# A three-layer graph network on one core: the waits ahead of the third support are written in another order, and four edits of the start-up

## Chip, cores and metric

The kernel runs on one core of one Trainium2 chip. The metric is the device time of one execution in microseconds (us); below, all times are in us unless ns is written. Three runs of the kernel before gave a median of 415.91 (414.12 to 416.34).

## What is computed

For each of 16 graphs with 512 nodes and 256 features, three graph convolutions, a residual and a LayerNorm:

```python
def _gcn_layer(x, adj, W, b):
    support = jnp.einsum('bnf,fh->bnh', x, W)
    return jnp.einsum('bnm,bmh->bnh', adj, support) + b
h = relu(_gcn_layer(x, adj, W1, b1))
h = relu(_gcn_layer(h, adj, W2, b2))
out = _layernorm(x + _gcn_layer(h, adj, W3, b3))     # x (16, 512, 256), adj (16, 512, 512), float32
```

## The kernel before

Every matrix product is done in three passes of TensorE: each operand is split into a rounded part (`_hi`, made by ScalarE or VectorE) and the rest (`_lo`, made by VectorE or GpSimd), and `three_passes` issues hi x hi, hi x lo and lo x hi into one accumulator. In the program each of these is a weight load (PEld in the profile) and a matmul (PE).

TensorE's program for one graph b has six stages: `aggregate` (adj x, 24 matmuls of 512 columns), `dense1` (times W1, 12 of 512), `support2` (times W2, 24 of 256), `hidden2` (adj times that, 24 of 512), `support3` (times W3, 24 of 256) and `output` (adj times that, 48 of 256). They are written out by hand so that graph b and graph b + 1 alternate: `step(r, u)` is `aggregate(b+1)`, `hidden2(b)`, `dense1(b+1)`, a wait, `support3(b)`, `support2(b+1)`, `output(b)`. The engines wait for each other through named semaphores. `h2_lo_ready` counts the halves of `h2T_lo` that VectorE has made, and `support3` waits for the first half, and twelve matmuls into its 24 for the second.

The wait between `dense1` and `support3` is for TensorE's own work: `h1_near_end` is raised by the last but one matmul of `dense1` (line 323). Here it is called the holding wait.

Graph b = 3r + u. Graphs 0 to 11 are run by a hardware loop of ROUNDS = 4 rounds with u = 0, 1, 2 written out inside it, where waits compare with registers; steps 12 and 13 follow the loop with constants, and then comes a last piece with the same hand-over from `dense1` to `support3` for b = 14. So `dense1` hands over to a held `support3` 15 times, four of them with u = 0 in the loop. The last graph's `support3` has no holding wait.

At the start, SyncE's queue issues the loads of graph 0 in pairs (a block of 128 columns of adj, a tile of 128 rows of x), then W1, W2, adj of graph 1 in one piece (line 221), biases, x of graph 1, and the rest. TensorE first runs `keep_warm`, seven matmuls of a tile of zeros that VectorE sets (line 741), then turns (transposes) a block and aggregates a tile in alternation (`aggregate_first`), then turns half of adj of graph 1 (`turn_second`) ahead of `dense1(0)`.

Of the kernel before, what the change touches and what calls it, by code (L numbers as in the profile page):

```python
# [34 lines left out]
P = 128  # L35
SLOTS = 3
SQ = 32
BANK = 512
EPS = 1e-5
WARM_UP = 7  # L40
DMA = 16

ALU = mybir.AluOpType
# [6 lines left out]
def gcn_resnorm(nc, x, adj, W1, b1, W2, b2, W3, b3, out):  # L50
    B, N, F = x.shape
    MT = N // P
# [7 lines left out]
    x_dram = x.rearrange("b (t p) f -> b p t f", p=P)  # L60
# [7 lines left out]
    with ExitStack() as ctx:  # L68
        def sb(name, shape, dt=F32):
            return ctx.enter_context(nc.sbuf_tensor(name, shape, dt))  # L70

        def bank(name):
            return ctx.enter_context(nc.psum_tensor(name, [P, BANK], F32))

        def sem(name):
            return ctx.enter_context(nc.semaphore(name))


        ident = sb("ident", [P, P])
        zeros = sb("zeros", [P, BANK], mybir.dt.bfloat16)  # L80
        w_raw = sb("w_raw", [P, 3, FT, F])
        w_hi = sb("w_hi", [P, 3, FT, F], F32R)
        w_lo = sb("w_lo", [P, 3, FT, F], F32R)
# [4 lines left out]
        x_rows = [sb(f"x_rows{s}", [P, MT, F]) for s in range(SLOTS)]  # L88
# [11 lines left out]
        h2T_hi = sb("h2T_hi", [P, FT, N], F32R)  # L100
        h2T_lo = sb("h2T_lo", [P, FT, N], F32R)
# [18 lines left out]
        acc_a = [bank(f"acc_a{k}") for k in range(2)]  # L120
# [12 lines left out]
        x_loaded = [sem(f"x_loaded{s}") for s in range(SLOTS)]  # L133
        x_tile_loaded = [sem(f"x_tile_loaded{t}") for t in range(MT - 1)]
# [1 line left out]
        bias_loaded, b3_loaded = sem("bias_loaded"), sem("b3_loaded")  # L136
        stored = [sem(f"stored{s}") for s in range(SLOTS)]
        const_set = sem("const_set")
        ident_ready, zeros_ready = sem("ident_ready"), sem("zeros_ready")
        w_hi_ready, w_lo_ready = sem("w_hi_ready"), sem("w_lo_ready")  # L140
        x_hi_ready, x_lo_ready = sem("x_hi_ready"), sem("x_lo_ready")

# [7 lines left out]
        h2_done, s3_done, y_done = sem("h2_done"), sem("s3_done"), sem("y_done")  # L150
# [5 lines left out]
        h2_hi_ready, h2_lo_ready = sem("h2_hi_ready"), sem("h2_lo_ready")  # L156
# [9 lines left out]
        def graph(r, u):  # L166

            return r * SLOTS + u
# [13 lines left out]
        def _(sp):  # L182
# [9 lines left out]
            def load_w(n, w):  # L192
                sp.dma_start(w_raw[:, n], w.rearrange("(t p) h -> p t h", p=P)).then_inc(w_loaded[n], DMA)
# [18 lines left out]
                    load_x(r, u + SLOTS)  # L212

            first_adj = adj_dram[0].rearrange("t p m -> p t m")
            for k, loaded in enumerate(x_tile_loaded + x_loaded[:1]):
                cols = slice(k * P, (k + 1) * P)
                sp.dma_start(adj_raw[0][:, :, cols], first_adj[:, :, cols]).then_inc(block_loaded[k], DMA)
                sp.dma_start(x_rows[0][:, k], x_dram[0, :, k]).then_inc(loaded, DMA)  # L218
            load_w(0, W1)
            load_w(1, W2)  # L220
            sp.dma_start(adj_raw[1][:], adj_dram[1].rearrange("t p m -> p t m")).then_inc(second_loaded, DMA)
# [95 lines left out]
        def _(pe):  # L317
            def three_passes(acc, st_hi, st_lo, mv_hi, mv_lo, start, stop, near_end=None):
# [4 lines left out]
                    mm.then_inc(near_end, 1)  # L323
                return nc.tensor.matmul(acc, st_lo, mv_hi, start=False, stop=stop)  # L324

            def keep_warm(times):

                for _ in range(times):
                    nc.tensor.matmul(acc_a[0][:], zeros[:, :P], zeros[:], start=True, stop=True)

            def turn_block(k):

                pe.wait_ge(block_loaded[k], DMA)
                for j in range(MT):
                    mm = nc.tensor.transpose(first_turned[k][:, j * P:(j + 1) * P],
                                             adj_raw[0][:, j, k * P:(k + 1) * P], ident[:])
                mm.then_inc(turn_done, 1)
# [27 lines left out]
            def aggregate(r, u):  # L365

                s, c = u % SLOTS, graph(r, u)
                pe.wait_ge(x_lo_ready, c + 1)
                for k in range(MT):
                    aggregate_tile(s, c, k)  # L370

            def aggregate_first():

                turn_block(0)
                for k in range(MT):
                    if k < MT - 1:
                        turn_block(k + 1)
                        pe.wait_ge(x_tile_lo_ready, k + 1)
                    else:
                        pe.wait_ge(x_lo_ready, 1)  # L380
                    aggregate_tile(0, 0, k)

            def dense1(r, u):

                c = graph(r, u)
                for h in range(FT):
                    cols = slice(h * P, (h + 1) * P)
                    for k in range(FT):
                        if h == 0:
                            pe.wait_ge(ax_lo_ready, 2 * c + k + 1)  # L390
                        mm = three_passes(acc_c[h][:], w_hi[:, 0, k, cols], w_lo[:, 0, k, cols],
                                          axT_hi[:, k], axT_lo[:, k], k == 0, k == FT - 1,
                                          h1_near_end if h == k == FT - 1 else None)
                    mm.then_inc(h1_done, 1)

            BY_K = [(m, k) for k in range(FT) for m in range(MT)]
            BY_BANK = [(h * PER_BANK + m, k) for h in range(HALVES) for k in range(FT) for m in range(PER_BANK)]

            def support(acc, hT_hi, hT_lo, layer, lo_ready, done, c, order):

                for i, (m, k) in enumerate(order):
                    half, at, cols = m // PER_BANK, m % PER_BANK * F, slice(m * P, (m + 1) * P)
                    if m == 0:
                        pe.wait_ge(lo_ready, 2 * c + k + 1)
                    first = all(n // PER_BANK != half for n, _ in order[:i])
                    last = all(n // PER_BANK != half for n, _ in order[i + 1:])
                    mm = three_passes(acc[half][:, at:at + F], hT_hi[:, k, cols], hT_lo[:, k, cols],
                                      w_hi[:, layer, k], w_lo[:, layer, k], first, last)
                    if last:
                        mm.then_inc(done, 1)  # L410
# [2 lines left out]

                support(acc_b, h1T_hi, h1T_lo, 1, h1_lo_ready, s2_done, graph(r, u), BY_K)

            def support3(r, u, order):

                pe.wait_ge(w_lo_ready, 3)
                support(acc_a, h2T_hi, h2T_lo, 2, h2_lo_ready, s3_done, graph(r, u), order)

            def hidden2(r, u, near_end=None):
                s, b = u % SLOTS, graph(r, u)
# [39 lines left out]
            def step(r, u):  # L462
                aggregate(r, u + 1)
                hidden2(r, u)
                dense1(r, u + 1)

                pe.wait_ge(h1_near_end, graph(r, u + 1) + 1)
                support3(r, u, BY_K)
                support2(r, u + 1)
                output(r, u, HALF_PARTS)  # L470

            pe.wait_ge(zeros_ready, 1)
            keep_warm(WARM_UP)
            pe.wait_ge(ident_ready, 1)
            aggregate_first()
            turn_second(0)
            turn_second(1)
# [12 lines left out]
            aggregate(0, B - 1)  # L492
            hidden2(0, B - 2)
            dense1(0, B - 1)
            pe.wait_ge(h1_near_end, B)
            support3(0, B - 2, BY_K)
            support2(0, B - 1)
            output(0, B - 2, HALF_PARTS[:1])
            hidden2(0, B - 1, h2_near_end)
# [7 lines left out]
        def _(act):  # L507
# [45 lines left out]
            def step(r, u, ahead, turning):  # L553
# [12 lines left out]
                if turning:  # L566
                    hi_of_turn(r, u + 2, 2)
                    hi_of_turn(r, u + 2, 3)

            for k in range(MT):  # L570
                hi_of_turn(0, 0, k)
            def hi_of_w(n):
# [41 lines left out]
        def _(dve):  # L614
# [123 lines left out]
                add(r, u, HALF_PARTS)  # L738
                scale(r, u, HALF_PARTS, mean)

            nc.vector.memset(zeros[:], 0.0).then_inc(zeros_ready, 1)
            def lo_of_w(n):
                if n == 1:
                    dve.wait_ge(w_loaded[n], DMA)
# [62 lines left out]
```

## Time and profile before

| | |
|---|---|
| median of 3 runs | 415.91 (414.12 to 416.34) |
| time of the profiled execution | 414.4 |
| its span, first to last instruction | 412.6 |
| TensorE (PE) busy | 404.3, 98% of the span |
| VectorE, ScalarE, GpSimd busy | 312.1 (76%), 181.5 (44%), 102.2 (25%) |
| mean granted clock of TensorE | 0.998 |

The profiled execution's time has 1.8 beside its span. Line numbers (L320) are those of the kernel before. A row of the timeline gives the start, the duration, the engine, the line, what is written from what, and in brackets the idle time ahead of it and what ended that.

### The profile page before, as it was taken

The numbers are of one execution on the slowest core, as the hardware profiler recorded it, in microseconds if no ns is written. First come the engines' busy times: TensorE is split into PE (matmuls) and PEld (weight loads), VectorE is DVE, ScalarE is ACT, GpSimd is POOL, SyncE is SP. The second block draws the span as 40 slices with busy tenths as digits, with TensorE's granted clock in tenths as the row PEclk, the third lists the DMA queues.
The fourth block names the chain that finished last, engine by engine and source line by source line (L and its number), as shares of the span: only waits on it lengthen the run. The fifth ranks groups of instructions, "written<-read, shape, count | busy, mean of one in ns | idle before, by whom it ended". The sixth has DMA issues, their size and how long they took to land.

```text
span 412.6 us, 6977 instructions
## 1 busy us (share of the span) xinstructions
PE 404.3 (98%) x2535; PEld 359.7 (87%) x2535; DVE 312.1 (76%) x649; ACT 181.5 (44%) x301; POOL 102.2 (25%) x77
## 2 busy tenths in 40 slices
PE   8999999999999999999999999999999999999994
PEld 5789989898898989989898898989989898898984
DVE  3765978869687795978869787795978869787545
ACT  3646163361725427163361725426163361725343
POOL 3222302323112232302323122232202323124012
PEclk9999999999999999999999999999999999999999
DMA  8984062260804417061260804418053260201003
GB/s 235 215 165 74 26 143 37 92 112 29 170 4 129 75 51 153 25 147 31 91 112 25 173 5 128 76 51 153 23 129 53 94 112 30 72 2 51 2 2 102
DMA packets 137341, 35.06 MB, mean 85 GB/s; under 512 B 117104, under 2 KB 136816, under 8 KB 137328
## 3 DMA queue, kind: packets, MB, share of 16 engines
q1 hardware_dynamic: 137184, 34.74, 38.3%
q8 instruction: 9, 0.15, 0.2%
q10 hardware_dynamic: 144, 0.13, 0.1%
q14 instruction: 4, 0.03, 0.0%
HBM read 26.48 MB, written 8.39 MB: 85 GB/s over the span
## 4 chain that ended last, share of the span: by engine, by line
PE 94%; DVE 2%; DMA 2%; SPq 1%; issue 0%; POOL 0%; DVEq 0%
PE acc_b L320 11%; PE acc_b L321 11%; PE acc_b L324 11%; PE acc_c L320 10%; PE acc_c L324 10%; PE acc_c L321 10%; PE acc_a L320 5%; PE acc_a L355 5%; PE acc_a L321 5%; PE acc_a L324 5%; PE acc_a L354 5%; PE acc_a L358 5%; DMA adj_raw<-in_adj 2%; SPq L218 0%; PE turned L344 0%; DVE stats L704 0%
## 5 line engine op out<-in xcount | busy, mean ns | idle before, releaser
L263 POOL TENSOR_TENSOR x_lo<-x_rows,x_hi 128x1024 fp32r<-128x1024 f32 x15 | 36.1, 2408 | 156.7 <-DVE x_hi L664 156.7
L320 PE MATMUL acc_c<-s_hi,adjT_hi 128*128 128x256 f32 x248 | 68.9, 278 | 0.3 <-DVE s_lo L637 0.3
L324 PE MATMUL acc_c<-s_hi,adjT_lo 128*128 128x256 f32 x248 | 68.8, 277 | 0.0
L321 PE MATMUL acc_c<-s_lo,adjT_hi 128*128 128x256 f32 x248 | 68.7, 277 | 0.0
L523 ACT ACTIVATE axT_hi<-acc_a 128x512 fp32r<-128x512 f32 x32 | 19.1, 598 | 105.7 <-PE acc_a L324 104.4
L516 ACT ACTIVATE adjT_hi<-turned 128x512 fp32r<-128x512 f32 x62 | 36.8, 599 | 52.8 <-DVE turned L620 48.5
L278 POOL TENSOR_TENSOR rstd<-var_eps,minus_half 128x2 f32<-128x2 f32 x30 | 22.3, 743 | 136.1 <-DVE var_eps L692 136.1
L718 DVE TENSOR_SCALAR y<-y,mean,rstd 128x256 f32<-128x256 f32 x56 | 50.3, 939 | 4.2 <-POOL rstd L278 3.3
L321 PE MATMUL acc_b<-adjT_lo,s_hi 128*128 128x512 f32 x128 | 49.8, 389 | 0.0
L320 PE MATMUL acc_b<-adjT_hi,s_hi 128*128 128x512 f32 x128 | 49.8, 389 | 0.0
L324 PE MATMUL acc_b<-adjT_hi,s_lo 128*128 128x512 f32 x128 | 49.8, 389 | 0.0
L320 PEld LDWEIGHTS acc_c<-s_hi,adjT_hi 128*128 128x128 f32 x248 | 46.5, 188 | 0.7 <-issue 0.4
L321 PEld LDWEIGHTS acc_c<-s_lo,adjT_hi 128*128 128x128 f32 x248 | 46.6, 188 | 0.0
L324 PEld LDWEIGHTS acc_c<-s_hi,adjT_lo 128*128 128x128 f32 x248 | 46.5, 188 | 0.0
L626 DVE TENSOR_TENSOR adjT_lo<-turned,adjT_hi 128x512 fp32r<-128x512 f32 x62 | 40.1, 687 | 4.4 <-ACT adjT_hi L516 2.4
L637 DVE TENSOR_TENSOR h2T_lo<-acc_b,h2T_hi 128x512 fp32r<-128x512 f32 x32 | 22.1, 691 | 26.5 <-ACT h2T_hi L532 26.5
L270 POOL TENSOR_TENSOR x_rows<-x_rows,b_rows 128x1024 f32<-128x1024 f32 x16 | 38.3, 2397 | 1.6 <-DMA b_rows<-in_b 1.6
L637 DVE TENSOR_TENSOR h1T_lo<-acc_c,h1T_hi 128x512 fp32r<-128x512 f32 x32 | 22.1, 692 | 21.3 <-ACT h1T_hi L532 21.3
L637 DVE TENSOR_TENSOR s_lo<-acc_b,s_hi 128x512 fp32r<-128x512 f32 x32 | 22.0, 692 | 21.1 <-ACT s_hi L523 21.0
L354 PE MATMUL acc_a<-adjT_hi,x_hi 128*128 128x512 f32 x96 | 37.7, 393 | 0.0
L355 PE MATMUL acc_a<-adjT_hi,x_lo 128*128 128x512 f32 x96 | 37.6, 391 | 0.0
L320 PE MATMUL acc_a<-w_hi,h2T_hi 128*128 128x256 f32 x128 | 37.0, 289 | 0.0
(90 smaller groups left out, 975.7 us busy)
## 6 DMA issues: line engine op xcount, KB each, us to landing
adj_raw<-in_adj SPq DMA_DIRECT2D x60, 256.0 KB, 4.5
out_y<-y SPq DMA_DIRECT2D x31, 256.0 KB, 2.2
x_rows<-in_x SPq DMA_DIRECT2D x15, 512.0 KB, 3.6
adj_raw<-in_adj SPq DMA_DIRECT2D x1, 1024.0 KB, 7.8
w_raw<-in_W SPq DMA_DIRECT2D x3, 256.0 KB, 5.2
x_rows<-in_x SPq DMA_DIRECT2D x4, 128.0 KB, 4.2
b_rows<-in_b SPq DMA_DIRECT2D x1, 512.0 KB, 11.0
out_y<-y ACTq DMA_DIRECT2D x1, 128.0 KB, 2.7
```

The lines of the kernel that those rows point to most:

```text
L263: nc.gpsimd.tensor_tensor(x_lo[:], x_rows[s][:], x_hi[:].bitcast(F32), ALU.subtract).then_inc(x_lo_ready, 1)
L270: nc.gpsimd.tensor_tensor(x_rows[s][:], x_rows[s][:], b3_rows[:], ALU.add).then_inc(x_biased, 1)
L278: nc.gpsimd.tensor_tensor(rstd[:, mine], var_eps[:, mine], minus_half[:, :len(tiles)], ALU.pow).then_inc(rstd_ready, 1)
L320: nc.tensor.matmul(acc, st_hi, mv_hi, start=start, stop=False)
L321: mm = nc.tensor.matmul(acc, st_hi, mv_lo, start=False, stop=False)
L324: return nc.tensor.matmul(acc, st_lo, mv_hi, start=False, stop=stop)
L354: nc.tensor.matmul(acc[:], hi, adjT_hi[s][:, k], start=k == 0, stop=False)
L355: nc.tensor.matmul(acc[:], lo, adjT_hi[s][:, k], start=False, stop=False)
L516: nc.scalar.activation(adjT_hi[u % SLOTS][:, k], source[:], ACT.Copy).then_inc(adjT_hi_ready, 1)
L626: nc.vector.tensor_tensor(adjT_lo[s][:, k], source[:], adjT_hi[s][:, k].bitcast(F32), ALU.subtract).then_inc(adjT_lo_ready, 1)
L637: nc.vector.tensor_tensor(lo[half], acc[half][:], hi[half].bitcast(F32), ALU.subtract).then_inc(lo_ready, 1)
L718: last = nc.vector.tensor_scalar(y[s][:, n], y[s][:, n], mean[:, n:n + 1], rstd[:, n:n + 1], ALU.subtract, ALU.mult)
```

## The change

Ahead of `support3` the waits are now written in this order: for the third weights (`w_lo_ready`), for both halves of `h2T_lo` together, and then the holding wait. `support3(..., True)` itself waits for nothing more. The last graph's `support3` is as before. At the start, x tile 0 is issued by ScalarE's queue and no longer by SyncE's; SyncE issues block 3 ahead of x tile 2; block 3 is turned right behind block 2, ahead of the aggregation of tile 1; and `keep_warm` runs eight matmuls of a constant of ones that exists before the engines start, so VectorE's memset of zeros and the wait for it are gone.

```diff
-WARM_UP = 7
+WARM_UP = 8
-            for k, loaded in enumerate(x_tile_loaded + x_loaded[:1]):
+            def load_block(k):
                 cols = slice(k * P, (k + 1) * P)
                 sp.dma_start(adj_raw[0][:, :, cols], first_adj[:, :, cols]).then_inc(block_loaded[k], DMA)
-                sp.dma_start(x_rows[0][:, k], x_dram[0, :, k]).then_inc(loaded, DMA)
+
+            def load_x_tile(t):
+                sp.dma_start(x_rows[0][:, t], x_dram[0, :, t]).then_inc((x_tile_loaded + x_loaded[:1])[t], DMA)
+
+            load_block(0)
+            load_block(1)
+            load_x_tile(1)
+            load_block(2)
+            load_block(3)
+            load_x_tile(2)
+            load_x_tile(3)
...
+            ones = nc.const_aps.tensor(1.0, (P, BANK), mybir.dt.bfloat16)
+
             def keep_warm(times):
                 for _ in range(times):
-                    nc.tensor.matmul(acc_a[0][:], zeros[:, :P], zeros[:], start=True, stop=True)
+                    nc.tensor.matmul(acc_a[0][:], ones[:, :P], ones, start=True, stop=True)
...
                 turn_block(0)
                 for k in range(MT):
                     if k < MT - 1:
-                        turn_block(k + 1)
+                        if k < MT - 2:
+                            turn_block(k + 1)
+                        if k == 1:
+                            turn_block(k + 2)
...
-                    if m == 0:
+                    if m == 0 and lo_ready is not None:
                         pe.wait_ge(lo_ready, 2 * c + k + 1)
...
-            def support3(r, u, order):
+            def support3(r, u, order, waited=False):

-                pe.wait_ge(w_lo_ready, 3)
-                support(acc_a, h2T_hi, h2T_lo, 2, h2_lo_ready, s3_done, graph(r, u), order)
+                if not waited:
+                    pe.wait_ge(w_lo_ready, 3)
+                support(acc_a, h2T_hi, h2T_lo, 2, None if waited else h2_lo_ready, s3_done, graph(r, u), order)
...
                 dense1(r, u + 1)
+                pe.wait_ge(w_lo_ready, 3)
+                pe.wait_ge(h2_lo_ready, 2 * graph(r, u) + 2)
                 pe.wait_ge(h1_near_end, graph(r, u + 1) + 1)
-                support3(r, u, BY_K)
+                support3(r, u, BY_K, True)
...
+            act.dma_start(x_rows[0][:, 0], x_dram[0, :, 0]).then_inc(x_tile_loaded[0], DMA)
             for k in range(MT):
                 hi_of_turn(0, 0, k)
...
-            nc.vector.memset(zeros[:], 0.0).then_inc(zeros_ready, 1)
```

How the waits stand in the built program can be seen in TensorE's order. First the kernel before, u = 0 in the loop: the end of `dense1` (accumulator acc_c) and the start of `support3` (acc_a). In brackets are the semaphores waited for, in the order of the instructions that carry them; the last one is carried by the row's own instruction (for a matmul, by its weight load), those ahead of it by instructions of the sequencer that only wait.

```order
L321 MATMUL acc_c<-axT_lo,w_hi 128x512
L324 MATMUL acc_c<-axT_hi,w_lo 128x512
L404 REGISTER_ALU [waits w_lo_ready,h1_near_end]
L320 MATMUL acc_a<-w_hi,h2T_hi 128x256 [waits h2_lo_ready]
L321 MATMUL acc_a<-w_lo,h2T_hi 128x256
```

The holding wait is on a register instruction between the two stages. The same place for u = 1, which u = 2, the steps behind the loop and b = 14 share, in the kernel before:

```order
L321 MATMUL acc_c<-axT_lo,w_hi 128x512
L324 MATMUL acc_c<-axT_hi,w_lo 128x512
L320 MATMUL acc_a<-w_hi,h2T_hi 128x256 [waits h2_lo_ready,w_lo_ready,h1_near_end]
L321 MATMUL acc_a<-w_lo,h2T_hi 128x256
L324 MATMUL acc_a<-w_hi,h2T_lo 128x256
```

Here the first weight load of `support3` carries the holding wait itself. The changed kernel, the same place, alike for all 15 hand-overs (L329, L330 and L333 are the three lines of `three_passes` there):

```order
L330 MATMUL acc_c<-axT_lo,w_hi 128x512
L333 MATMUL acc_c<-axT_hi,w_lo 128x512
L329 MATMUL acc_a<-w_hi,h2T_hi 128x256 [waits h1_near_end,h2_lo_ready,w_lo_ready]
L330 MATMUL acc_a<-w_lo,h2T_hi 128x256
L333 MATMUL acc_a<-w_hi,h2T_lo 128x256
```

The register instruction is gone, and the holding wait has moved from the weight load (11 places) or the register instruction (4) to an instruction that only waits, with `h2_lo_ready`, in front of the load; the load now carries `w_lo_ready`. The second place is SyncE's queue at the start, before:

```order
L217 DMA adj_raw<-in_adj 128x4x128
L218 DMA x_rows<-in_x 128x256
L217 DMA adj_raw<-in_adj 128x4x128
L218 DMA x_rows<-in_x 128x256
L217 DMA adj_raw<-in_adj 128x4x128
L218 DMA x_rows<-in_x 128x256
L217 DMA adj_raw<-in_adj 128x4x128
L218 DMA x_rows<-in_x 128x256
L193 DMA w_raw<-in_W 128x2x256 x2
L221 DMA adj_raw<-in_adj 128x4x512
```

and in the changed kernel:

```order
L216 DMA adj_raw<-in_adj 128x4x128 x2
L219 DMA x_rows<-in_x 128x256
L216 DMA adj_raw<-in_adj 128x4x128 x2
L219 DMA x_rows<-in_x 128x256 x2
L192 DMA w_raw<-in_W 128x2x256 x2
L230 DMA adj_raw<-in_adj 128x4x512
```

One issue fewer stands ahead of adj of graph 1, the 1 MB load.

## Rows read from the trace of the kernel before

**Rows 1.** The page: busy time by engine, and the chain that ended last.
```profile
PE 404.3 (98%) x2535; PEld 359.7 (87%) x2535; DVE 312.1 (76%) x649; ACT 181.5 (44%) x301; POOL 102.2 (25%) x77
...
PE 94%; DVE 2%; DMA 2%; SPq 1%; issue 0%; POOL 0%; DVEq 0%
```

**Rows 2.** The chain in order of time, one piece of each aggregation: start, duration.
```profile
47.33 0.46 PE acc_a L358 x2
...
71.95 0.46 PE acc_a L358 x2
...
96.55 0.46 PE acc_a L358 x2
...
121.64 0.46 PE acc_a L358 x2
```

**Rows 3.** Timeline, hand-over of b = 3 (u = 0), and its output's end.
```profile
108.63 0.39 PE L321 MATMUL acc_c<-axT_lo,w_hi 128*128 128x512 f32 x1
...
109.15 0.19 PEld L320 LDWEIGHTS acc_a<-w_hi,h2T_hi 128*128 128x128 f32 x1 [0.32 <-issue]
...
109.37 0.28 PE L321 MATMUL acc_a<-w_lo,h2T_hi 128*128 128x256 f32 x1
...
120.56 0.39 PE L354 MATMUL acc_a<-adjT_hi,x_hi 128*128 128x512 f32 x1
```

**Rows 4.** Timeline, the same four places of b = 4 (u = 1).
```profile
133.73 0.39 PE L321 MATMUL acc_c<-axT_lo,w_hi 128*128 128x512 f32 x1
...
134.18 0.19 PEld L320 LDWEIGHTS acc_a<-w_hi,h2T_hi 128*128 128x128 f32 x1 [0.25 <-PE acc_c L321]
...
134.40 0.28 PE L321 MATMUL acc_a<-w_lo,h2T_hi 128*128 128x256 f32 x1
...
145.17 0.39 PE L354 MATMUL acc_a<-adjT_hi,x_hi 128*128 128x512 f32 x1
```

**Rows 5.** Timeline of the start, VectorE and the weight loads it releases.
```profile
10.73 0.69 DVE L626 TENSOR_TENSOR adjT_lo<-acc_b,adjT_hi 128x512 fp32r<-128x512 f32 x1 [0.93 <-ACT adjT_hi L516]
...
11.54 0.19 PEld L320 LDWEIGHTS acc_a<-adjT_hi,x_hi 128*128 128x128 f32 x1 [0.52 <-issue]
...
17.56 0.69 DVE L637 TENSOR_TENSOR h1T_lo<-acc_c,h1T_hi 128x512 fp32r<-128x512 f32 x1 [0.70 <-ACT h1T_hi L532]
...
18.30 0.19 PEld L320 LDWEIGHTS acc_b<-w_hi,h1T_hi 128*128 128x128 f32 x1 [0.18 <-DVE h1T_lo L637]
```

**Rows 6.** Timeline, two other stretches of 256-column matmuls: first support2, output of b = 14.
```profile
18.53 0.28 PE L321 MATMUL acc_b<-w_lo,h1T_hi 128*128 128x256 f32 x1
...
21.15 0.40 PE L354 MATMUL acc_a<-adjT_hi,x_hi 128*128 128x512 f32 x1
...
395.18 0.28 PE L321 MATMUL acc_c<-s_lo,adjT_hi 128*128 128x256 f32 x1
...
397.77 0.28 PE L324 MATMUL acc_c<-s_hi,adjT_lo 128*128 128x256 f32 x1
```

**Rows 7.** Timeline of VectorE, second half of h2T_lo of b = 3.
```profile
107.89 0.69 DVE L637 TENSOR_TENSOR h2T_lo<-acc_b,h2T_hi 128x512 fp32r<-128x512 f32 x1 [0.96 <-ACT h2T_hi L532]
```

**Rows 8.** Timeline of the start.
```profile
0.72 1.28 ACT L516 ACT_TABLE_LOAD   x1 [0.72 <-PEq L795]
...
1.18 3.17 PE L329 MATMUL acc_a<-zeros 128*128 128x512 bf16 x7 [1.18 <-DVE zeros L741]
...
1.22 0.49 SPq L218 DMA_DIRECT2D x_rows<-in_x  x1
...
5.82 0.47 SPq L221 DMA_DIRECT2D adj_raw<-in_adj  x1
...
13.17 1.38 DVE L637 TENSOR_TENSOR axT_lo<-acc_a,axT_hi 128x512 fp32r<-128x512 f32 x2
...
13.65 1.09 PE L344 MATMUL turned<-ident,adj_raw 128*128 128x128 f32 x8 [0.46 <-DMA adj_raw<-in_adj]
```

**Rows 9.** One window of the start: busy time by engine, clock, DMA share, GB/s.
```profile
5.00:13.60 8.60, 7.47 (x37) 5.45 (x36) 5.52 (x11) 3.89 (x7) 2.22 (x3) 1.00 1.02 332
```

More of the change, by code:

```diff
@@ L79, in gcn_resnorm @@
         ident = sb("ident", [P, P])
-        zeros = sb("zeros", [P, BANK], mybir.dt.bfloat16)
         w_raw = sb("w_raw", [P, 3, FT, F])
@@ L138, in gcn_resnorm @@
         const_set = sem("const_set")
-        ident_ready, zeros_ready = sem("ident_ready"), sem("zeros_ready")
+        ident_ready = sem("ident_ready")
         w_hi_ready, w_lo_ready = sem("w_hi_ready"), sem("w_lo_ready")
@@ L465, in step @@
                 dense1(r, u + 1)
+                pe.wait_ge(w_lo_ready, 3)
+                pe.wait_ge(h2_lo_ready, 2 * graph(r, u) + 2)
                 pe.wait_ge(h1_near_end, graph(r, u + 1) + 1)
-                support3(r, u, BY_K)
+                support3(r, u, BY_K, True)
                 support2(r, u + 1)
                 output(r, u, HALF_PARTS)
-            pe.wait_ge(zeros_ready, 1)
             keep_warm(WARM_UP)
@@ L494, in _ @@
             dense1(0, B - 1)
+            pe.wait_ge(w_lo_ready, 3)
+            pe.wait_ge(h2_lo_ready, 2 * (B - 2) + 2)
             pe.wait_ge(h1_near_end, B)
-            support3(0, B - 2, BY_K)
+            support3(0, B - 2, BY_K, True)
             support2(0, B - 1)
```

## The prediction

> **What bounds the kernel.** I read the page first: TensorE is busy for 98% of the span and is 94% of the chain that ended last [rows 1]. So only two things can move the time: idle time of TensorE, nearly all of it in the first 20 us, and the pace at which its matmuls follow each other. The chain in order of time shows that the pace is not the same in each step: the same piece of the aggregation recurs after 24.62, 24.60 and then 25.09 us [rows 2]. The timeline gives the three-step pattern a place. The long period is that of u = 0 in the loop, four times in all (b = 0, 3, 6, 9); the other eleven hand-overs (u = 1 and 2, b = 12 and 13 behind the loop, and b = 14) are alike and short.
>
> I then put one slow hand-over beside a fast one. In the slow step [rows 3] the first weight load of `support3` starts at 109.15, which is 0.13 after the end of the matmul that raises `h1_near_end` (108.63 + 0.39 = 109.02), and from the second matmul of `support3` to the next aggregation 95 matmuls take 120.56 - 109.37 = 11.19, or 117.8 ns each. In the fast step [rows 4] the load comes 0.06 after that matmul's end (134.18 against 134.12), and the same 95 take 10.77, or 113.4 ns each. So a slow step loses 0.07 at the hand-over and 11.19 - 10.77 = 0.42 in the pace of the 96 matmuls behind it. The sum, 0.49, is the difference of the periods (25.09 - 24.61 = 0.48). The slow pace, once begun, lasts through `support3`, `support2` and `output`, and ends at the next stage of 512 columns. What differs at its beginning is one thing in the program's order: with u = 0 the holding wait sits on a register instruction, in the eleven others on the weight load itself.
>
> **The third support's waits.** The register instruction goes, which by itself would make u = 0 like the others. But the order of the built program shows that the weight load keeps the wait that is written first and the others go ahead of it into an instruction that only waits. The holding wait, now written last, thus leaves the weight load in all 15 hand-overs. What does a load behind such an instruction cost? At the start there is one of each [rows 5]: the load of the last tile's aggregation stands behind a separate wait for `adjT_lo`, and starts 0.12 after VectorE's end (11.54 against 10.73 + 0.69 = 11.42); the load of the first `support2` carries its wait and starts 0.05 after (18.30 against 18.25). So the hand-over will be near 0.12, like the slow steps' 0.13 and unlike the fast steps' 0.06: 0.06 more in eleven steps, 0.01 less in four.
>
> The Trainium skill (Perfetto Trace Analysis, Identifying Dependency Chains) says that an instruction with several waits may get EventSemaphore instructions ahead of it that carry the additional ones. The trace agrees that such a wait releases its load later (0.12 against 0.05).
>
> The larger unknown is the pace. Its bounds are the two paces: 0 (all steps at 113.4) and 0.42 a step (at 117.8). I take the slow one, because the late load is what all four long steps share and none of the eleven short steps has, and 0.12 is nearer to 0.13 than to 0.06. The sum: ten full steps x (0.42 + 0.06) = 4.8; b = 14, where only 72 matmuls of 256 columns follow (half of its output), 72 x 4.4 ns + 0.06 = 0.38; four steps of u = 0 x -0.01 = -0.04. Together +5.1. The bounds are all 15 steps short (four lots of -0.49, -2.0) and all of them long (10 x 0.49 + 0.39 = +5.3).
>
> Waiting for both halves of `h2T_lo` costs nothing: the second half is done at 108.58 [rows 7], 0.44 ahead of the end of the matmul that ends the hold (109.02). If that cover went, each step would lose what it lacks. The wait that falls out twelve matmuls into `support3` was met long before; 0.
>
> **The start.** TensorE's last stop ahead of the loop is for adj of graph 1: its turning starts at 13.65 after 0.46 idle, on the DMA issued at 5.82 [rows 8]. With x tile 0 off SyncE's queue, everything behind it is issued 0.49 earlier (duration of that issue, 1.22). The load can land between 0 and 0.49 earlier: the DMA engines are full from 5.0 to 13.6 (share 1.02, [rows 9]), so all that counts is how much idle DMA time between 2 and 5 us is filled. I take 0.35, since most of an earlier start of a full queue is kept. Next in line is the end of the aggregation: `dense1` needs the first half of `axT_lo`, at 13.17 + 0.69 = 13.86, 0.6 ahead of the turning's end (14.5), so it doesn't bind unless the aggregation gets later.
>
> The Trainium skill (DMA: Bandwidth & Descriptors, Issuing engines are not separate DMA queues) says that transfers issued by several engines share the same 16 DMA engines and that this saves only the issue time. By it the gain here is at most the issue.
>
> The eight warm-up matmuls cost nothing. Seven follow each other from 1.18 to about 4.14, 0.42 each, the pace of 512 columns at 1.2 GHz; the other engines start at 0.72 to 0.85 [rows 8], so eight that need no memset end between 4.1 and 4.25, about where seven ended. What hides a 0.1 is the wait for block 1. ScalarE's issue is hidden as well, as its first result is wanted only when block 0 is turned. Turning block 3 early puts TensorE behind that block's landing ahead of tile 1, a few tenths later than now, and gives them back: no turning between tiles 1 and 3 and no wait for `adjT_lo` ahead of the last (0.3 now). I price it 0, with bounds -0.1 and +0.3. The start: -0.35, bounds -0.6 and +0.3.
>
> **Sum.** +5.1 - 0.35 = +4.8. On the profiled execution's own time 414.4 + 4.8 = 419.2. It lies 1.5 below the median of the runs; on that, 415.9 + 4.8 = **420.7**.
>
> **The rivals.**
> *B, the pace is fast in every step, the hand-over is late.* The pace could be set by the register instruction and not by the lateness. For it: the first `support2`, behind a real stop of TensorE, runs at (21.15 - 18.53) / 23 = 114 ns, so idling alone doesn't bring the slow pace; and the output of b = 14, whose load does carry its holding wait and comes on time, runs slow all the same, (397.77 - 395.18) / 22 = 117.7 ns [rows 6]. Against it: that load carries its wait too in the first case, and in the second the operands are other ones. Price: 4 x -0.43 + 11 x 0.06 - 0.35 = -1.4, 414.5.
> *C, the hold works as in the eleven fast steps, everywhere.* This needs a wait instruction that releases its load as early as a wait on the load; rows 5 speak against it. 4 x -0.49 - 0.35 = -2.3, 413.6: the other side, faster.
> *D, the pace differs by the kind of step*, as it does now. One kind (u = 0, 1 or 2 with those behind the loop) slow: -1.4 + 5 x 0.42 = +0.7, 416.6; two kinds +2.8, 418.7.
> What decides between B and the forecast is whether the second matmul of `support3` is followed after 113 or after 118 ns; all the rest is small.
>
> **Chances.** Forecast 0.55, B 0.25, D 0.12, C 0.08. A difference under 0.5% (2.1 us) can't be told from none here. Slower by more: the forecast and half of D, 0.61. Within: B, the other half of D and some of C, 0.31. Faster: the rest of C and the edge of B, 0.08. The forecast's own range is 419.0 to 422.2 (start from -0.6 to +0.3, and the 1.5 between profile and median). To hold 8 in 10 it has to take in D and most of B: 414.3 to 422.3.
>
> **What the changed profile will show.** For the forecast: periods of 25.1 in every step; PEld's first load of `support3` 0.11 to 0.13 after the end of the near-end matmul; about 118 ns a matmul from there to the aggregation; the turning of adj of graph 1 at 13.2 to 13.5. Wrong if matmuls behind the hand-over are 113 ns apart (B), if the load comes at 0.06 (C), or if the turning of block 3 holds TensorE so long that `dense1(0)` starts after 14.5.

## The result, and the profile after

The changed kernel took 413.11 (median of 20 executions, 412.41 to 413.98), the kernel before beside it 414.93 (20 executions, 413.79 to 416.37): ratio 0.9952, interval 0.9941 to 0.9963. That is 1.8 us faster where 4.8 slower was forecast. The median of three on which the forecast stood, 415.91, was itself 1.0 above the median of the 20: 12 of the 20 lie at 413.8 to 415.0 and 8 at 415.7 to 416.4, and two of the three were of the 8. A ratio leaves out executions more than 1.5% above the fastest of their kernel, which matters for e14 and e16 below.

The page of the changed kernel, its busy times and the chain that ended last, answers [rows 1]:

```profile
PE 404.0 (98%) x2536; PEld 358.4 (87%) x2536; DVE 310.8 (75%) x648; ACT 181.6 (44%) x301; POOL 102.7 (25%) x77
...
PE 94%; DMA 2%; DVE 2%; SPq 1%; issue 0%; POOL 0%; DVEq 0%
```

Nothing has moved between the engines. The chain in order of time answers [rows 2]: the same piece of four aggregations.

```profile
47.32 0.46 PE acc_a L369 x2
...
72.01 0.46 PE acc_a L369 x2
...
96.70 0.46 PE acc_a L369 x2
...
121.40 0.46 PE acc_a L369 x2
```

The periods are 24.69, 24.69 and 24.70. Before, eleven steps took 24.61 and four 25.09. So all steps are now alike, and each lies near the short kind: 11 x 0.08 longer and 4 x 0.40 shorter, -0.7 in all. The timeline of the hand-over of b = 3 answers [rows 3] (L329, L330 and L333 are the three lines of a product):

```profile
108.78 0.39 PE L330 MATMUL acc_c<-axT_lo,w_hi 128*128 128x512 f32 x1
...
109.29 0.19 PEld L329 LDWEIGHTS acc_a<-w_hi,h2T_hi 128*128 128x128 f32 x1 [0.32 <-issue]
...
109.52 0.28 PE L330 MATMUL acc_a<-w_lo,h2T_hi 128*128 128x256 f32 x1
...
109.75 0.28 PE L329 MATMUL acc_a<-w_hi,h2T_hi 128*128 128x256 f32 x1
...
120.31 0.39 PE L365 MATMUL acc_a<-adjT_hi,x_hi 128*128 128x512 f32 x1
```

The load comes 0.12 after the end of the matmul that raises the semaphore (108.78 + 0.39 = 109.17), as forecast. But the 95 matmuls from the second one on take 120.31 - 109.52 = 10.79, or 113.6 ns each, where 118 was forecast. (109.75 - 109.52 for two is still the slower spacing, so the pace is found a few matmuls in.) The start, against [rows 8]:

```profile
0.73 0.43 ACTq L588 DMA_DIRECT2D x_rows<-in_x  x1
...
0.76 3.57 PE L340 MATMUL acc_a<-const-bfloat16-1.0 128*128 128x512 bf16 x8 [0.76 <-PEq L813]
...
5.36 0.47 SPq L230 DMA_DIRECT2D adj_raw<-in_adj  x1
...
7.39 1.03 PE L346 MATMUL acc_b<-ident,adj_raw 128*128 128x128 f32 x8
...
12.14 0.39 PE L333 MATMUL acc_a<-adjT_hi,x_lo 128*128 128x512 f32 x1
...
13.94 1.09 PE L355 MATMUL turned<-ident,adj_raw 128*128 128x128 f32 x8 [1.41 <-DMA adj_raw<-in_adj]
14.79 0.48 PE L329 MATMUL acc_c<-axT_hi,w_hi 128*128 128x512 f32 x1
```

Blocks 2 and 3 are turned together (x8), and the aggregation of graph 0 ends at 12.14 + 0.39 = 12.53. The same matmul in the timeline of the kernel before, and ahead of it the turning of block 1:

```profile
5.68 0.66 PE L335 MATMUL turned<-ident,adj_raw 128*128 128x128 f32 x4 [0.60 <-DMA adj_raw<-in_adj]
...
12.80 0.39 PE L324 MATMUL acc_a<-adjT_hi,x_lo 128*128 128x512 f32 x1
```

There it ended at 13.19, and block 1 had been waited for 0.60. The changed kernel's TensorE then waits 1.41 for adj of graph 1: issued 0.46 earlier than before, its turning begins 0.3 later. This execution was the longest of the 20 (413.98), and another one shows the start from its better side. The timeline of e18_after_fourth (412.65), the same program:

```profile
12.03 0.39 PE L333 MATMUL acc_a<-adjT_hi,x_lo 128*128 128x512 f32 x1
12.78 1.09 PE L355 MATMUL turned<-ident,adj_raw 128*128 128x128 f32 x8 [0.36 <-DMA adj_raw<-in_adj]
13.63 0.47 PE L329 MATMUL acc_c<-axT_hi,w_hi 128*128 128x512 f32 x1
```

`dense1(0)` begins at 13.63, against 14.79 above and 13.65 + 0.84 = 14.49 before. The landing of that load moves by 1.2 between executions of one program.

### The profile page after: what moved, and what is told of

It reads as the page before. It is cut to its first block, busy times and chain, and to the rows that moved or that the text cites. A ratio compares the mean times of both kernels' runs of the same rounds, so it can differ in the third digit from the quotient of the medians.

```text
span 412.2 us, 6974 instructions
## 1 busy us (share of the span) xinstructions
PE 404.0 (98%) x2536; PEld 358.4 (87%) x2536; DVE 310.8 (75%) x648; ACT 181.6 (44%) x301; POOL 102.7 (25%) x77
## 4 chain that ended last, share of the span: by engine, by line
PE 94%; DMA 2%; DVE 2%; SPq 1%; issue 0%; POOL 0%; DVEq 0%
PE acc_b L329 11%; PE acc_b L330 11%; PE acc_b L333 11%; PE acc_c L329 10%; PE acc_c L333 10%; PE acc_c L330 10%; PE acc_a L329 6%; PE acc_a L366 5%; PE acc_a L330 5%; PE acc_a L365 5%; PE acc_a L333 5%; PE acc_a L369 5%; DMA adj_raw<-in_adj 2%; PE turned L355 0%; SPq L216 0%; DVE stats L723 0%
## 5 line engine op out<-in xcount | busy, mean ns | idle before, releaser
L329 PE MATMUL acc_c<-s_hi,adjT_hi 128*128 128x256 f32 x248 | 68.7, 277 | 0.3 <-DVE s_lo L656 0.3
L330 PE MATMUL acc_c<-s_lo,adjT_hi 128*128 128x256 f32 x248 | 68.5, 276 | 0.0
L333 PE MATMUL acc_c<-s_hi,adjT_lo 128*128 128x256 f32 x248 | 68.5, 276 | 0.0
L330 PE MATMUL acc_b<-adjT_lo,s_hi 128*128 128x512 f32 x128 | 49.8, 389 | 0.0
L329 PE MATMUL acc_b<-adjT_hi,s_hi 128*128 128x512 f32 x128 | 49.8, 389 | 0.0
L333 PE MATMUL acc_b<-adjT_hi,s_lo 128*128 128x512 f32 x128 | 49.8, 389 | 0.0
L329 PEld LDWEIGHTS acc_c<-s_hi,adjT_hi 128*128 128x128 f32 x248 | 46.6, 188 | 0.7 <-issue 0.4
L330 PEld LDWEIGHTS acc_c<-s_lo,adjT_hi 128*128 128x128 f32 x248 | 46.6, 188 | 0.0
L333 PEld LDWEIGHTS acc_c<-s_hi,adjT_lo 128*128 128x128 f32 x248 | 46.6, 188 | 0.0
L329 PE MATMUL acc_a<-w_hi,h2T_hi 128*128 128x256 f32 x128 | 36.7, 287 | 0.0
```

The costliest lines, as they stand in the source:

```text
L329: nc.tensor.matmul(acc, st_hi, mv_hi, start=start, stop=False)
L330: mm = nc.tensor.matmul(acc, st_hi, mv_lo, start=False, stop=False)
```

## The experiments

The kernels ran in five sessions. In each, all its kernels and the kernel before alternated on one chip; sessions 1 and 4 were on the same chip, the others each on another. "Late load" below: the first weight load of `support3` stands behind the instruction that carries the holding wait.

**e1_waits_only** is the kernel before with the new waits alone.

```diff
...
                 dense1(r, u + 1)
+                pe.wait_ge(w_lo_ready, 3)
+                pe.wait_ge(h2_lo_ready, 2 * graph(r, u) + 2)
                 pe.wait_ge(h1_near_end, graph(r, u + 1) + 1)
-                support3(r, u, BY_K)
+                support3(r, u, BY_K, True)
...
```

> The kernel before with the new order of the third support's waits alone; the start as before. By the changed kernel's profile (theory P) the slow pace of the four u = 0 steps is gone (4 x -0.40) and the eleven other hand-overs are 0.08 later (+0.9), so 0.7 us faster than before, and all periods 24.69. Rival M: the medians fell by 1.8, more than the two profiles tell, and all of that is the waits': 1.8 faster. Rival S: the waits are worth nothing in the median and the start made the gain: 0.

Measured in session 1: 419.94 (419.73 to 421.55), before 413.08; ratio 1.0181 (1.0161 to 1.0201). All periods of the profile are 25.11, its b = 14 runs at 118 ns too, and its span is 418.0 against 412.6: +5.4 where the waits were forecast at +5.1.

**e2_start_only** is the changed kernel with the waits as before.

```diff
-                pe.wait_ge(w_lo_ready, 3)
-                pe.wait_ge(h2_lo_ready, 2 * graph(r, u) + 2)
                 pe.wait_ge(h1_near_end, graph(r, u + 1) + 1)
-                support3(r, u, BY_K, True)
+                support3(r, u, BY_K)
...
```

> The four edits of the start alone, the third support's waits as before. If the medians' 1.8 is 0.7 from the waits and the rest from the start, this is 1.1 us faster than before (theory P). Rival M: 0. The profile of the changed kernel alone would say 0.4 slower, as its first loop aggregation starts at 21.53 against 21.15. The four u = 0 steps keep periods of 25.09.

412.19 (411.59 to 413.19), ratio 0.998 (0.997 to 0.9991): 0.9 faster. Its hand-over of b = 3 has the register instruction and the late load of before:

```profile
108.53 0.19 PEld L329 LDWEIGHTS acc_a<-w_hi,h2T_hi 128*128 128x128 f32 x1 [0.33 <-issue]
...
108.75 0.28 PE L330 MATMUL acc_a<-w_lo,h2T_hi 128*128 128x256 f32 x1
...
119.53 0.39 PE L365 MATMUL acc_a<-adjT_hi,x_hi 128*128 128x512 f32 x1
```

95 matmuls in 10.78, the fast pace. Here the register instruction is followed by the fast pace and, in the same session, the wait instruction by the slow one (e1): the reverse of [rows 3] and of the changed kernel's profile.

**e3_load_holds** is the changed kernel with the holding wait written first, so that the weight load carries it in all 15 hand-overs. **e4_no_hold** leaves the holding wait out.

```diff
                 dense1(r, u + 1)
+                pe.wait_ge(h1_near_end, graph(r, u + 1) + 1)   # e3 alone
                 pe.wait_ge(w_lo_ready, 3)
                 pe.wait_ge(h2_lo_ready, 2 * graph(r, u) + 2)
-                pe.wait_ge(h1_near_end, graph(r, u + 1) + 1)   # e3 and e4
...
```

> The changed kernel with the holding wait written first, so that the first weight load of support3 carries it in all 15 hand-overs and no register instruction stands there. If the pace depends on the register instruction or on a late load (theory P), all steps have periods of 24.61 and the kernel is 15 x 0.08 = 1.2 us faster than the changed one. Rival: the load's own wait needs the second wait inside support3 to stay in pace; then some steps run at 118 ns and it is slower than the changed kernel by up to 5 us.

> The changed kernel without the holding wait (TensorE's own order of matmuls keeps the data right). Theory P, the hold sets the pace: all 15 steps run support3, support2 and output at 118 ns, 0.42 a step more than in the changed kernel but 0.18 less at the hand-over, so 15 x 0.24 = 3.6 us slower. Rival: the pace is set by what stands in the sequencer's way, and with nothing there it is 113 ns: then 15 x 0.18 = 2.7 us faster than the changed kernel.

e3: 411.81 (411.26 to 412.96), ratio 0.9968 (0.9954 to 0.9982). e4: 416.63 (416.19 to 417.26), ratio 1.0084 (1.007 to 1.0097). The timelines of b = 3, e3 first:

```profile
107.62 0.39 PE L333 MATMUL acc_c<-axT_hi,w_lo 128*128 128x512 f32 x1
107.84 0.19 PEld L329 LDWEIGHTS acc_a<-w_hi,h2T_hi 128*128 128x128 f32 x1 [0.25 <-PE acc_c L330]
107.85 0.38 PE L329 MATMUL acc_a<-w_hi,h2T_hi 128*128 128x256 f32 x1
...
108.06 0.28 PE L330 MATMUL acc_a<-w_lo,h2T_hi 128*128 128x256 f32 x1
...
118.83 0.39 PE L365 MATMUL acc_a<-adjT_hi,x_hi 128*128 128x512 f32 x1
```

```profile
108.86 0.39 PE L333 MATMUL acc_c<-axT_hi,w_lo 128*128 128x512 f32 x1
108.86 0.19 PEld L329 LDWEIGHTS acc_a<-w_hi,h2T_hi 128*128 128x128 f32 x1
109.09 0.28 PE L329 MATMUL acc_a<-w_hi,h2T_hi 128*128 128x256 f32 x1
...
109.21 0.28 PE L330 MATMUL acc_a<-w_lo,h2T_hi 128*128 128x256 f32 x1
...
120.40 0.40 PE L365 MATMUL acc_a<-adjT_hi,x_hi 128*128 128x512 f32 x1
```

Without the hold the load starts together with `dense1`'s last matmul, no time is lost at the hand-over, and 95 matmuls take 11.19: 118 ns. With the hold on the load it starts 0.22 after that matmul's start, `support3` follows as soon as without it (0.23), the second matmul 0.1 later, and the other 95 take 10.77. So the hold costs 0.1 and gives 0.42 a step. The Trainium skill (TensorE: Matmul & The Clock Gate, the array is 16x 32x32) says that TensorE's queue can pull weight loads ahead of matmuls in flight. The trace agrees: in e4 the load runs beside a matmul that ends only at 109.25. The hold is a limit on that.

Two theories were then open: that the addresses of the tiles decide the pace behind a late load (the changed kernel has one tile less), or that this very program has it. **e5_pad** adds a tile that nobody uses where the zeros stood, in the changed kernel; **e6_waits_moved** is e1 and **e7_before_moved** the kernel before, both with the zeros declared last; **e8_before_again** is the kernel before.

```diff
+        pad = sb("pad", [P, BANK], mybir.dt.bfloat16)      # e5
```

> The changed kernel with an unused tile of 1,024 bytes a partition in the place where the tile of zeros stood, so that all later tiles lie at their addresses of before; not an instruction differs otherwise. Theory L (where the tiles lie decides whether a late hand-over ends in the 118 ns pace): as in the run with the waits alone, all 15 steps at 118 ns with periods of 25.11, so 0.42 x 15 = 6 us slower than the changed kernel, near 419. Rival T (the edits of the start decide by the time or the instructions ahead of the loop): unchanged, 24.69 and near 413.

> The kernel before with the new waits alone, and the tile of zeros declared last instead of second, so that the other tiles lie at the changed kernel's addresses. Theory L: the slow pace of the run with the waits alone is gone, periods 24.69, about 6 us under its 419.9, near 414. Rival T: 419.9 as there, 25.11.

> The kernel before, nothing changed but that the tile of zeros is declared last. Theory L: the four u = 0 steps run at 113 ns in spite of the register instruction, as in the run with the start alone, so 4 x 0.42 = 1.7 us faster than before. Rival T: as before, periods of 25.09 in four steps.

> The kernel before once more, for a second profile. If the pace of a step is fixed by the program, the same four steps are slow (25.09) and all others 24.61; if it is chance in each execution, other steps are. The start may differ by some tenths with the landing of the load of adj of graph 1.

In session 2, where the kernel before took 414.37: e5 412.64 (ratio 0.9962, 0.9948 to 0.9977), e6 413.79 (0.9986, 0.9971 to 1.0001), e7 414.39 (1.0009, 0.9995 to 1.0023), e8 one time, 414.15. e6 came out as theory L has it, but e5 and e7 did not: e7 is as before and e5 as the changed kernel, so the addresses alone do not decide. The profiles of e7 and e8 have the same four slow steps as the first one of the kernel before. But e6, with the same waits as e1, is 6 us faster, and the chain in order of time of e5 shows something else:

```profile
120.22 0.46 PE acc_a L370 x2
...
144.91 0.46 PE acc_a L370 x2
...
170.02 0.46 PE acc_a L370 x2
```

24.69, then 25.11 with the hand-over of b = 5 in it. Within this one execution three of the 15 steps are slow (b = 5, 9 and 13), with hand-overs that read alike to 0.01 up to the matmul at which the others change their spacing. So it is not fixed by the program, and not once for an execution either.

**e9_waits_again, e10_after_again, e11_start_again, e12_load_holds_again** are e1, the changed kernel, e2 and e3, unchanged, on a third chip.

> The kernel with the new waits alone once more, beside the changed one on one chip. Theory X (the pace after a late hand-over is decided by the chip or the moment, not by the program): it now runs like the changed kernel, mostly at 113 ns, near 413.7. Theory Q (this very program, with these addresses and this start, falls into 118 ns): all steps slow again, 419 to 421, while the changed kernel on the same chip is near 413.

> The changed kernel once more. Theory Q: near 413, 15 steps at 113 ns. Theory X: like the run beside it, and if that one is at 420, this one too.

> The start alone once more. Where the four u = 0 steps run at 113 ns in spite of the register instruction (as in its first run) the kernel before on that chip has to be near 413 as well (theory X); theory Q: they are at 113 ns here whatever the kernel before does.

> The holding wait on the weight load in all 15 steps, once more. Both theories: all at 113 ns from the second matmul on, periods 24.61, 1.2 us under the changed kernel, since its load is never late.

The changed kernel's five times are 413.98 (the profiled one), 418.88, 418.93, 419.49 and 419.7: median 418.93, ratio 1.0127 (1.0088 to 1.0166). e9: 415.37 (profiled), 419.33, 419.83, 421.42; ratio 1.0152 (1.0108 to 1.0196). Both profiles have the fast pace in all 15 steps; e9's is 1.4 longer than e10's by its start. e11 412.2, ratio 0.9962 (0.9944 to 0.9981); e12 412.02, ratio 0.9956 (0.9938 to 0.9974). The same program on the same chip takes 413 or 419, which ends theory L as well. The hand-over of b = 3 in e11 is slow, where the same code was fast in e2:

```profile
108.14 0.19 PEld L329 LDWEIGHTS acc_a<-w_hi,h2T_hi 128*128 128x128 f32 x1 [0.32 <-issue]
...
108.36 0.28 PE L330 MATMUL acc_a<-w_lo,h2T_hi 128*128 128x256 f32 x1
...
119.55 0.39 PE L365 MATMUL acc_a<-adjT_hi,x_hi 128*128 128x512 f32 x1
```

Still open were the lateness of the load against the kind of instruction that holds it, and a profile of the changed kernel at 419. **e13_hold_early** and **e14_hold_late** keep the hold on the load, as e3, and move its release: in e13 it is raised one matmul earlier (the same line of `three_passes` also moves the hold ahead of the second half of the output of b = 14), in e14 the load waits for the end of the last one. **e15_load_holds_third** is e3, **e16_after_third** the changed kernel; **e17_hold_late_again** and **e18_after_fourth** are e14 and the changed kernel, in a fifth session.

```diff
-                pe.wait_ge(h1_near_end, graph(r, u + 1) + 1)
+                pe.wait_ge(h1_done, 2 * graph(r, u + 1) + 2)       # e14
...
```

> The load carries the hold in all 15 places, as in load_holds, but the semaphore is raised one matmul earlier (0.4 us). If it is the stop of TensorE at the hand-over that starts the fast pace, the load finds its wait met or nearly so, the 15 steps run at 118 ns as without a hold, and the time is near 416.6 (+4 to +5 over load_holds). If it is enough that the load has a wait on TensorE's own work, the pace stays 113 ns, the gap of 0.1 ahead of support3 goes in 15 steps, and the time is about 1.5 below load_holds, near 410.4. Half and half (the steps mixed): 412 to 415.

> The load carries the hold in all 15 places, and waits for the end of dense1's last matmul, 0.4 us later than in load_holds. The delay alone is 15 x 0.3 to 0.4, +4.5 to +6. If only the kind of instruction decides the pace, the matmuls behind it are 113 ns apart: 416.3 to 418. If a late load brings the slow pace, they are 118 ns apart and each step loses 0.42 more: 422 to 424.

> The kernel of load_holds again. If a hold on the load is proof against what lengthened the changed kernel, 411.4 to 412.6 as both times before, with all steps fast, whatever after_third gives on this chip. If not, 416 to 418 in some of its runs.

> The changed kernel again. Where a late load is followed by the fast pace, 413 to 414; where by the slow one, 418.9 to 419.7. Either value, or both in different runs, is consistent with a pace that is decided at the time of execution; a value between 414.5 and 418 in most runs would mean that the steps of one execution differ, and a further cause.

> The kernel of hold_late again, for its profile. Its three other times of 422.0 to 422.3 are 10.4 above load_holds, 0.69 in each of 15 steps. If a late load brings the slow pace, the profile has 118 ns between the matmuls behind it and a step is 0.42 + about 0.3 longer than in load_holds. If the pace is 113 ns, the whole 0.69 stands ahead of support3.

> The changed kernel again. If a condition of the execution decides, and it is one that makes the changed kernel's late load slow and that of the kernel before fast, then where this gives mostly 413 the kernel before gives mostly 414.3 and more, and where this gives 419 it gives 412.6 to 413.3. If the two have nothing to do with each other, their shares vary on their own.

e13: 416.53 (416.27 to 416.66), ratio 1.0059 (1.0025 to 1.0093). All steps are at 118 ns, as without a hold: a hold that ends one matmul (0.23, not the 0.4 of the expectation) earlier is none. e15: 411.73 (411.4 to 412.1), ratio 0.9944 (0.991 to 0.9978). e16's six times: 412.93, 413.21, 418.74, 419.18, 419.38, 419.49 (median 418.96 beside 414.22; ratio 1.0022, 0.9961 to 1.0082). Its profile is of 419.49:

```profile
109.14 0.39 PE L330 MATMUL acc_c<-axT_lo,w_hi 128*128 128x512 f32 x1
...
109.65 0.19 PEld L329 LDWEIGHTS acc_a<-w_hi,h2T_hi 128*128 128x128 f32 x1 [0.32 <-issue]
...
109.88 0.28 PE L330 MATMUL acc_a<-w_lo,h2T_hi 128*128 128x256 f32 x1
...
121.07 0.40 PE L365 MATMUL acc_a<-adjT_hi,x_hi 128*128 128x512 f32 x1
```

The load is 0.12 late, as in the profile of 413.98, and the 95 matmuls take 11.19, or 117.8 ns: the forecast's picture, in all 15 steps, at a granted clock of 1.00 as in the fast profiles. The whole difference between 413 and 419 is this pace: 14 x 0.41 + 0.3 = 6.0.

e14's times are 421.96, 422.05 and 422.25, and one of another kind that is told at the end (ratio 1.0194, 1.0154 to 1.0234), those of the same kernel as e17 414.54 to 415.6 (median 415.19; 1.0006, 0.9991 to 1.0021), with this hand-over of b = 3:

```profile
108.79 0.39 PE L333 MATMUL acc_c<-axT_hi,w_lo 128*128 128x512 f32 x1
109.24 0.19 PEld L329 LDWEIGHTS acc_a<-w_hi,h2T_hi 128*128 128x128 f32 x1 [0.48 <-PE acc_c L333]
...
109.46 0.28 PE L330 MATMUL acc_a<-w_lo,h2T_hi 128*128 128x256 f32 x1
...
120.23 0.39 PE L365 MATMUL acc_a<-adjT_hi,x_hi 128*128 128x512 f32 x1
```

So a load that carries its own wait, but comes 0.45 after the last matmul's start and not 0.22, goes either way too, if e14's long times are the slow pace. That is worked out and not read: 415.2 + 6.0 = 421.2, which leaves 0.9 of the 422.1 open. In e17 a step takes 24.83, 0.22 more than in e3, and not the 0.69 of the expectation. e18: 412.86 (412.65 to 413.28), ratio 0.995 (0.9932 to 0.9969).

The five sessions side by side, with the result's own runs. "Short" for the kernel before is a time up to 413.4 (four slow steps less would be 414.4 - 4 x 0.4 = 412.8):

| | before, short | late load by the new waits |
|---|---|---|
| result | 0 of 20 | changed kernel 412.4 to 414.0, 20 of 20 |
| session 1 | 14 of 19 | e1 419.7 to 421.6, 5 of 5 |
| session 2 | 0 of 22 | e5, e6 412.6 to 415.1, 17 of 17 |
| session 3 | 11 of 19 | e10 near 419 in 4 of 5, e9 in 3 of 4 |
| session 4 | 4 of 11 | e16 near 419 in 4 of 6 |
| session 5 | 1 of 17 | e18 412.7 to 413.3, 6 of 6 |

The two go against each other: where the kernel before is never or seldom short, the late load by the new waits is fast, and where it is short more often, that one is slow in most executions. It looks as if in executions of one kind a late load behind the register instruction ends slow and one behind the wait instruction fast, and in the other kind the reverse. This is read from shares: no program has both late loads, no short execution of the kernel before was profiled, and e5 mixes the paces in one execution. What makes an execution of the one kind or the other wasn't found. The kernel whose loads are on time has neither: its three profiles (e3, e12, e15) have all steps fast, and its 25 executions on two chips lie within 411.26 to 412.96, room for a few slow steps of 0.42 at most.

## Why the prediction was wrong

**What held.** The order of the waits makes the load late in all 15 hand-overs: 0.12 after the matmul's end where 0.12 was forecast. The second half of `h2T_lo` is hidden by 0.43 (forecast 0.44; it is done at 108.05 + 0.69 = 108.74). What decides is the pace, and its price is right: 0.42 a step.

**The step that failed** is "I take the slow one, because the late load is what all four long steps share and none of the eleven short steps has". A late load does not bring the slow pace; it takes away what secures the fast one. Lateness is shared by all slow steps of the kernel before, and also by all the fast ones of the changed kernel. In the result the pace behind the wait instruction was the fast one (in the profile, and by their times in all 20 executions). That is rival B's picture, with its loop sum of 4 x -0.43 + 11 x 0.06 = -1.06 measured as -0.7, since each step ends 0.08 above the short kind and not 0.06. But B's reason, that the register instruction sets the pace, fails too: in e2 the same instruction is followed by the fast pace. In e1, and in most late-load executions of sessions 3 and 4, the forecast's picture held. One profile of before held one kind of execution only, and in that kind the four slow steps all had a register instruction too: lateness and instruction could not be told apart from it, neither of them turned out to fix the pace, and the inference gave the chance of 0.55 to one of them.

**The start** was mis-sized: -0.35, bounds -0.6 and +0.3, measured as -0.9 in session 1 (412.19 against 413.08), -1.1 in session 3 (412.2 against 413.27), and -1.15 between e5 and e6 of session 2 (412.64 against 413.79), which differ by the start. The turning of adj of graph 1 waits for the later of two things, the landing and the end of the aggregation. Before, the aggregation's end (13.19) stood 0.46 ahead of the turning, so little more could be had. With the new start the aggregation ends at 12.4 to 13.0 in thirteen profiles (13.0 to 13.4 in five with the old one), and in e3 and e15 the turning then begins at 12.77 and 12.65 with no wait for the load. Two edits can have moved that end: turning block 3 early, which was priced 0, and the earlier issue of block 1, whose wait the forecast took only as cover for 0.1. TensorE idled 0.35 to 1.06 for block 1 in six profiles with the old start, and never more than 0.29 at a time ahead of the turning in the thirteen with the new one. No run splits the 1.0 between them and the queue.

The long wait for block 1 has a further price, which the timeline of e9 (old start) shows:

```profile
6.26 1.11 PE L335 MATMUL turned<-ident,adj_raw 128*128 128x128 f32 x4 [1.06 <-DMA adj_raw<-in_adj]
...
8.03 0.63 PE L354 MATMUL acc_a<-adjT_hi,x_hi 128*128 128x512 f32 x1
8.45 0.63 PE L355 MATMUL acc_a<-adjT_hi,x_lo 128*128 128x512 f32 x1
...
15.28 1.03 PE L344 MATMUL turned<-ident,adj_raw 128*128 128x128 f32 x8
```

Behind 1.06 of idling, matmuls of 512 columns follow each other after 0.43, as in the warm-up, and only from about 10 on after 0.23. (0.43 for 512 columns is the 1.2 GHz level; the profile's granted clock reads 1.00 there all the same. Why it comes here and not in the other five profiles with this start is open.) The first aggregation of the loop starts at 22.90, 1.8 later than the 21.13 of e1, which has the same start. One profile alone shows this, but 8 of the 20 executions of the kernel before beside the result lie 1.5 above the other 12, and none of the changed kernel's do. That the new start does away with such executions is worked out from these times. It also makes the counts of short executions in the table a lower bound, as a short one with this start takes about 412.9 + 1.7 = 414.6 and reads as a long one.

The warm-up cost nothing, as forecast: its eight matmuls end at 0.76 + 3.57 = 4.33, where the seven ended at 1.18 + 3.17 = 4.35 [rows 8].

**The sum** closes: -0.7 in the loop and -0.9 to -1.15 at the start, taken from other sessions, give -1.6 to -1.85, and 413.11 - 414.93 is -1.8. The two profiles differ by 0.4 only, since the changed kernel's is of its slowest execution, with a late landing. Rival B's 414.5 had the right picture of the loop, but its start was too small and it stood on the 415.9 of three runs. Rival C's 413.6 lies nearer to the 413.11, and that is luck: its sign, a load at 0.06, did not come. The measured time lies below 414.3 too, the lower end of the range of 8 in 10. The upper end of the forecast's own range, 422.2, does not follow from its terms: 415.9 + 5.1 + 0.3 is 421.3.

**The best version** is e3's, the start edits and the hold on the load everywhere: 411.7 to 412.0 in three sessions, 0.3% to 0.6% below the kernel before. The changed kernel was 418.93 beside its 412.02 in session 3, and 412.93 to 419.49 beside its 411.73 in session 4.

## What to carry to other kernels

Where a weight load has several waits, write them so that the load itself carries the one that is met last, and see in the built order that it does; the others can stand ahead of it. It isn't enough by itself: in e17 the load carries its wait and is still 0.22 later than in e3, and in e13 the wait ends too early to hold anything back. Without the hold the kernel took 416.63 (e4), with it 411.81 (e3). When the steps of a loop fall into two periods in one profile, what the slow steps share may be the condition under which the pace is open, and not its cause: take profiles of several executions, on more than one chip, before pricing it. A change whose load is late should be timed in several sessions; here one session said 0.5% faster and another 1.3% slower.

## What the runs showed of the hardware

- Matmuls of 256 columns, each with its own weight load, have two stable paces at the same granted clock (1.00), 113.3 and 117.8 ns. Behind `dense1` the pace is found within some five matmuls of the stage's first and then held for 96. With a first load that starts 0.22 after `dense1`'s last matmul it was fast in every such step of every profile (and in 25 executions of e3, e12 and e15 by their times); with one that starts at once it was slow in every such step of e4's and e13's profiles (10 executions by their times); at 0.28 it was either, and at 0.45 fast in e17, and slow by the times in e14.
- Elsewhere the pace follows other conditions. The first `support2` runs at 114 ns in the kernel before [rows 6] and at (21.53 - 18.82) / 23 = 118 ns in the changed kernel's profile. And the last graph's `support3`, whose load starts at once behind an output that runs at 117.7 [rows 6], changes to the fast pace without any stop, in every profile but that of 2334.85 told of below. In the kernel before, (400.51 - 398.02) / 22 = 113.2 ns:

```profile
397.78 0.19 PEld L320 LDWEIGHTS acc_a<-w_hi,h2T_hi 128*128 128x128 f32 x1
...
398.02 0.28 PE L321 MATMUL acc_a<-w_lo,h2T_hi 128*128 128x256 f32 x1
...
400.51 0.28 PE L324 MATMUL acc_a<-w_hi,h2T_lo 128*128 128x256 f32 x1
```

- The landing of the 1 MB load of adj of graph 1 varies with nothing changed: the turning behind it began at 12.78, 13.13, 13.94 and 14.04 in four profiles of the changed kernel. With the old start it began at 13.6 to 14.3 in five profiles. In the sixth (e9, 15.28) it did not wait for the load at all, as told above.
- One of e14's four executions, the profiled one, took 2334.85. TensorE alone was slow, from the start (eight warm-up matmuls take 10.55 against 3.57): its matmuls of 256 columns follow each other after 0.64, while VectorE's halves of `h1T_lo` still take 0.69, and the granted clock reads 1.00.

```profile
176.69 0.69 DVE L656 TENSOR_TENSOR h1T_lo<-acc_c,h1T_hi 128x512 fp32r<-128x512 f32 x1 [7.34 <-ACT h1T_hi L550]
...
177.75 0.98 PE L329 MATMUL acc_a<-w_hi,h2T_hi 128*128 128x256 f32 x1
...
178.39 0.98 PE L330 MATMUL acc_a<-w_lo,h2T_hi 128*128 128x256 f32 x1
```

  The other three executions of that kernel and ten of it in session 5 don't show it, and its cause is open.
